# A new order of a step, and of its PSUM pairs, in a two-layer convolution kernel on eight cores

## The chip, the cores and the metric

The kernel runs on the eight cores of one Trainium2 chip. Each core takes 4 of the 32 images and works alone; no core talks to another. The metric is the device time in microseconds (us) of the slowest core.

## The reference, cut to what matters

```python
def gn(v):   # 32 groups of 2 channels, over the whole image; no weights
    ...
# layer 0: 3x3 convolution with the signs of its weights
x = x + conv3x3(gn(x), sign(w0) * alpha)
# layer 1
h = einsum('oc,bchw->bohw', w_in, gn(x))         # 64 -> 256 channels
h = irfft2(rfft2(h in patches of 8x8) * filt)    # a filter on each 8x8 patch
h = depthwise_conv3x3(h, w_dw)
x1, x2 = split(h)
x = x + einsum('oc,bchw->bohw', w_out, gelu(x1) * x2)
# x: (32, 64, 112, 112) float32
```

## The kernel before

**Tiling.** Two images make a pair that fills the 128 partitions (2 x 64 channels); a core has two pairs, called image 0 and image 1 here (`n` in the code). An image is cut into 14 strips of 8 rows. The work of the second layer on a strip is cut into patches of 8x8: blocks of two patches, 7 blocks a strip.

**What happens to a strip.** For layer 0, ScalarE normalises it (`strip32`, `strip16`), GpSimd makes the low half of the split into two float16 numbers (`low_strip`), four DMAs of SP's queue fold the halves into the ring `S` (`fold`), TensorE runs nine taps (`convolution`, 3.6 us) and VectorE adds the result to `X` (`convolved`) and takes its statistics (`stats_1`). For layer 1: ScalarE normalises the strip into patches (`normalise_patches`), TensorE transposes them (`transposed`), ScalarE evicts (`pixels`), TensorE transforms (`forward_transform`), ScalarE evicts (`spectrum`). TensorE widens to 256 channels in four groups of blocks (`widened`, groups 0 to 3, group 3 being half as wide), VectorE multiplies by the filter (`filtered`). TensorE evaluates each group at nodes (`evaluated`, seven of them), VectorE multiplies by the taps (`weighted` 0 to 6, into a ring of three buffers `v32`), ScalarE makes the high half (`high_nodes`) and GpSimd the low half (`low_nodes`). TensorE interpolates back in three thirds of the width, each for two halves of the channels (`interpolated(third, half)`). VectorE adds what the strip above left over (`carried0`, `carried1`), ScalarE applies the gelu (`gelu`) and keeps the lower edge (`keep0`, `keep1`), VectorE multiplies the halves (`gated`), TensorE projects (`projected`), and VectorE adds the result to `X` (`residual`), from which SP stores it.

**Stages.** At first all of layer 0 is done for image 0, and a part for image 1, while inputs load. From about 121 us on the kernel goes in steps, one for each strip: step `t` of image `n` is `image(n, ...)`'s loop in each engine's program. In it strip `t` is transformed (`front`), strip `t-1` is widened, filtered and evaluated (`MID`; its running number is `i`), strip `t-2` interpolated and gated (`up`), strip `t-3` projected (`done`). Step `t=1` of image 0 also convolves three strips of image 1 (`fill`), the steps `t=10` to `12` two each (`conv`); the strips that these need are normalised and split in the steps `t=9` to `11` (`NORM_STEPS`). At `t=13` the statistics of image 1 are closed (`groups_1`, `shift_1`). One step without `front` and a tail follow image 1.

**What sets the order.** Each engine works its own list in the order in which the program writes it, and semaphores join the lists. PSUM's eight banks are four pairs, `SLOT[0]` to `SLOT[3]`; every product of a step is written to a pair that the text names, and TensorE waits, ahead of it, for whoever empties that pair. So the order of a step and the table of pairs are one thing, written by hand in the five `image` functions (`pool` L503, `act` L615, `dve` L822, `pe` L1055). Waits that the prediction speaks of: `high_nodes(0)`, `(2)` and `(4)` wait for interpolations of the strip before, as `v_hi` and `v_lo` exist once (`FREED_BY`); `weighted(k)` waits for `low_nodes(k-3)`, by the ring; `convolution(j)` waits for the fold of strip `j+1`; `normalise_patches` and all of ScalarE's work go strictly in order.

Of the kernel before, what the change touches and what calls it, by code (L numbers as in the profile page):

```python
# [99 lines left out]
def build(nc, x, conv_w, alpha, w_in, w_dw, filt, w_out, forward, pick, pair, apart, identity, nodes, taps, ext, out):  # L100
# [71 lines left out]
    with ctx:  # L172
# [67 lines left out]
        FILL_BANKS = (SLOT[3], SLOT[2], SLOT[2])  # L240
        Y_SLOT = {(0, 0): 2, (0, 1): 0, (1, 0): 2, (1, 1): 3, (2, 0): 2, (2, 1): 2}
# [4 lines left out]
        def y_of(b, s, third, half):  # L246

            bank = SLOT[1] if (b, s) == LAST and (third, half) == (2, 1) else SLOT[Y_SLOT[third, half]]
            return PS[:, bank:bank + IMGS, 0:EXT * YC].rearrange("p i (r c) -> p i r c", c=YC)
# [225 lines left out]
        def _(pool):  # L475
# [61 lines left out]
        def _(act):  # L537
# [75 lines left out]
            def image(n, prev, front, more):  # L613

                for t in range(0 if n else 1, STRIPS if front else MID):  # L615
# [20 lines left out]
                    high_nodes(b, s, 1)  # L636
                    if len(strips) > 1:
                        strip32(n + 1, strips[1])
                        strip16(n + 1, strips[1])
                    high_nodes(b, s, 2)  # L640
                    if up:
                        gelu(*up, 2)
                        keep0(*up, 2)
                    high_nodes(b, s, 3)
                    if up:
                        keep1(*up, 1)
                    if front:
# [9 lines left out]
                    high_nodes(b, s, 5)  # L657
                    high_nodes(b, s, 6)
# [30 lines left out]
        def _(dve):  # L689
# [137 lines left out]
            def image(n, prev, front, more):  # L827

                for t in range(0 if n else 1, STRIPS if front else MID):
# [5 lines left out]
                    filtered(b, s, 0, SLOT[0])  # L835
                    if up:
                        carried0(*up, 0)
                    filtered(b, s, 1, SLOT[1])
                    if done:
                        residual(*done, SLOT[3])  # L840
                    if more and t == GROUP1_STEP:
                        groups_1(n + 1)
                    if fill:
                        stats_1(n + 1, FILL[0] - 1)
                        convolved(n + 1, FILL[0], FILL_BANKS[0])
                    weighted(b, s, 0, SLOT[0])
                    weighted(b, s, 1, SLOT[2])
                    filtered(b, s, 3, SLOT[1])
# [3 lines left out]
                    if conv:  # L852
                        first, second = conv_strips(t)
                        convolved(n + 1, first, SLOT[3])
                        stats_1(n + 1, first)
# [4 lines left out]
                    if conv:  # L860
                        convolved(n + 1, second, SLOT[0])
                    if fill:
                        stats_1(n + 1, FILL[0])
                        convolved(n + 1, FILL[1], FILL_BANKS[1])
                    filtered(b, s, 2, SLOT[1])
                    weighted(b, s, 2, SLOT[3])
# [14 lines left out]
                    if fill:  # L881
                        convolved(n + 1, FILL[2], FILL_BANKS[2])
                        stats_1(n + 1, FILL[2])
                    weighted(b, s, 5, SLOT[1])
                    if more and t == GROUP1_STEP - 1:
                        channels_1(n + 1)
                    weighted(b, s, 6, SLOT[3])
# [55 lines left out]
            for q in range(2):  # L943
                residual(b, s, SLOT[0], q)

        @block.tensor
        def _(pe):
# [108 lines left out]
            def image(n, prev, front, more):  # L1056

                for t in range(0 if n else 1, STRIPS if front else MID):
# [6 lines left out]
                    widened(b, s, 0, SLOT[0])  # L1065
                    if i:
                        pe.wait_ge(dve_v, NV * i - 1)
                    else:
                        pe.wait_ge(dve_conv, STRIPS + FILL[0] - 1)
                    widened(b, s, 1, SLOT[1])  # L1070
                    if up:
                        if i > 1:
                            pe.wait_ge(*gate_kept((i - 2) // STRIPS, (i - 2) % STRIPS, 2))
                        else:
                            pe.wait_ge(dve_conv, STRIPS + EARLY)
                        interpolated(*up, 0, 0)
                    if i:
                        pe.wait_ge(dve_v, NV * i)
                    if more and t == GROUP1_STEP:
# [3 lines left out]
                    if fill:  # L1083
                        convolution(n + 1, FILL[0], FILL_BANKS[0])
                    pe.wait_ge(dve_hf, 4 * i + 1)
                    evaluated(b, s, 0, SLOT[0])
# [13 lines left out]
                    pe.wait_ge(dve_hf, 4 * i + 2)  # L1100
                    widened(b, s, 3, SLOT[1])
                    if up:
                        pe.wait_ge(dve_v, NV * i + 1)
                        interpolated(*up, 0, 1)
                    if conv:
                        first, second = conv_strips(t)
                        pe.wait_ge(act_xT, n * STRIPS + t + 1)
                        convolution(n + 1, first, SLOT[3])
                        pe.wait_ge(*gate_kept(*up, 0))
                        convolution(n + 1, second, SLOT[0])  # L1110
                    pe.wait_ge(dve_v, NV * i + 2)
                    if up:
                        interpolated(*up, 1, 0)
                    if fill:
                        convolution(n + 1, FILL[1], FILL_BANKS[1])
                    pe.wait_ge(dve_hf, 4 * i + 3)
                    widened(b, s, 2, SLOT[1])
                    if conv:
# [111 lines left out]
```

## Time and profile before

| | us |
|---|---|
| median of 3 runs | 670.24 (669.81 to 672.68) |
| profiled execution | 669.77 |
| its span on the slowest core | 667.7 (659.8 to 667.7 over the cores) |
| TensorE, VectorE busy | 599.0, 576.1 |
| GpSimd, ScalarE busy | 465.1, 414.9 |
| granted TensorE clock, mean of core 0 | 0.992 of full speed |

The page gives busy time by engine, and 40 slices of the span. Matmuls are pipelined and their ends are modelled, so that a busy TensorE is not TensorE at its peak. The chain of waits follows the work that ended last backwards, at each step to what released it. The windows give the busy time of each engine in a stretch; a stretch that begins and ends with the same operation of two successive steps gives one step.

### The profile page before, as it was taken

To read this page: it belongs to the slowest core of one execution; us is meant where nothing else is said; L and a number is where in the kernel's file an instruction comes from. 1 tells how busy PE (TensorE), PEld (TensorE's weight loads), DVE (VectorE), ACT (ScalarE), POOL (GpSimd) and SP (SyncE) were. 2 spreads that over 40 slices of the span, in tenths; PEclk is the share of its full clock that TensorE was granted. 3 is DMA by queue.
4 is the path that set the end of the run, shared out by engine and by line. 5 is a ranking of instruction groups with operands and counts; after the bars stand their busy time and mean duration, and the time that the engine had idled before them with its cause. 6 is when DMAs were issued, how large, how long until landed. Compare 5 with 4: busy or idle time off the path is not lost.

```text
span 667.7 us, 26419 instructions; the slowest of 8 cores (659.8 to 667.7 us)
## 1 busy us (share of the span) xinstructions
PE 599.0 (90%) x11784; PEld 369.5 (55%) x11784; DVE 576.1 (86%) x747; ACT 414.9 (62%) x576; POOL 465.1 (70%) x233
## 2 busy tenths in 40 slices
PE   0239999999999999899999899999999999999984
PEld 0125766556666555556566465556666666665642
DVE  4776876788999999878788999999999999999994
ACT  0125655447777777876465576677777777767752
POOL 0024543378888888695684688888888888788884
PEclk9998999999999999989999999999999999999999
DMA  8896754210000030120310000000000000000001
GB/s 265 283 240 182 197 122 100 57 30 4 26 30 30 31 140 30 44 72 16 86 44 3 29 30 30 34 27 30 30 31 30 29 6 29 30 30 31 30 29 60
DMA packets 17543, 43.17 MB, mean 65 GB/s; under 512 B 3254, under 2 KB 11288, under 8 KB 17432
## 3 DMA queue, kind: packets, MB, share of 16 engines
q1 hardware_dynamic: 17432, 41.50, 20.9%
q8 instruction: 93, 1.52, 0.9%
q14 instruction: 18, 0.15, 0.1%
HBM read 15.57 MB, written 12.85 MB: 43 GB/s over the span
## 4 chain that ended last, share of the span: by engine, by line
PE 40%; DVE 22%; POOL 15%; issue 8%; DMA 7%; ACT 5%; SPq 1%; DVEq 0%; ACTq 0%; POOLq 0%
POOL v_lo L500 14%; PE PS L1022 13%; PE PS L976 11%; DVE v L792 9%; PE PS L1039 7%; DVE hf L782 6%; PE PS L1008 6%; DMA S<-halves 4%; ACT v_hi L587 3%; DMA X<-in_x 3%; DVE X L775 2%; PE PS L1052 1%; POOL halves L494 1%; PE PS L997 1%; DVE PS L802 1%
## 5 line engine op out<-in xcount | busy, mean ns | idle before, releaser
L500 POOL TENSOR_TENSOR v_lo<-v,v_hi 128x1024 f16<-128x1024 f32 x196 | 415.1, 2141 | 111.5 <-ACT v_hi L587 111.4
L792 DVE TENSOR_TENSOR v<-PS,smul 128x1024 f32<-128x1024 f32 x196 | 233.3, 1216 | 13.3 <-POOL v_lo L500 10.5
L587 ACT ACTIVATE v_hi<-v 128x1024 f16<-128x1024 f32 x196 | 204.0, 1054 | 52.5 <-PE PS L1039 47.4
L1022 PE MATMUL PS<-hf,c_nodes 64*64 64x512 f32 (+1 forms) x1792 | 189.4, 548 | 1.1 <-DVE hf L782 1.1
L1039 PEld LDWEIGHTS PS<-c_ext,v_hi 64*128 64x128 f16 x3360 | 99.5, 93 | 47.9 <-DVE v L792 37.1
L1039 PE MATMUL PS<-c_ext,v_hi 64*128 64x60 f16 (+2 forms) x3360 | 111.1, 186 | 15.7 <-DVE v L792 8.4
L782 DVE TENSOR_TENSOR hf<-PS,mult 128x1024 f32<-128x1024 f32 (+1 forms) x112 | 120.8, 1081 | 1.2 <-PE PS L1008 1.2
L976 PE MATMUL PS<-S,csign 128*64 128x448 f16 (+2 forms) x1068 | 104.0, 355 | 13.6 <-DMA S<-halves 12.9
L1022 PEld LDWEIGHTS PS<-hf,c_nodes 64*64 64x64 f32 x1792 | 60.6, 132 | 97.4 <-issue 42.2
L1039 PE MATMUL PS<-c_ext,v_lo 64*128 64x60 f16 (+2 forms) x3360 | 110.4, 185 | 1.7 <-issue 1.7
L1008 PE MATMUL PS<-win_sb,xf 64*128 64x256 f32 x784 | 107.0, 396 | 1.3 <-DVE v L792 1.3
L1039 PEld LDWEIGHTS PS<-c_ext,v_lo 64*128 64x128 f16 x3360 | 98.4, 93 | 6.2 <-issue 1.9
L976 PEld LDWEIGHTS PS<-S,csign 128*64 128x64 f16 x1068 | 64.6, 114 | 51.7 <-issue 15.5
L494 POOL TENSOR_TENSOR halves<-n,halves 128x896 f16<-128x896 f32 x26 | 47.6, 1832 | 47.1 <-ACT halves L552 47.1
L1008 PEld LDWEIGHTS PS<-win_sb,xf 64*128 64x128 f32 x784 | 68.3, 187 | 19.8 <-issue 6.1
L824 DVE TENSOR_TENSOR g<-PS,gel 128x608 f32<-128x608 f32 (+2 forms) x84 | 66.2, 788 | 9.3 <-PE PS L1039 1.1
L600 ACT ACTIVATE gel<-PS 128x608 f32<-128x608 f32 (+2 forms) x84 | 56.4, 671 | 21.9 <-DVE PS L802 21.9
L567 ACT ACTIVATE xT<-PS 128x896 f32<-128x896 f32 x28 | 25.7, 917 | 67.3 <-PE PS L987 67.3
L552 ACT ACTIVATE halves<-X,norm 128x896 f16<-128x896 f32 x28 | 31.5, 1129 | 55.9 <-DVE norm L717 28.2
L757 DVE SCALAR_TENSOR_TENSOR X<-PS,alpha_sb,X 128x896 f32<-128x896 f32 x28 | 32.2, 1149 | 30.5 <-PE PS L976 30.2
L1052 PE MATMUL PS<-g,wout_sb 128*64 128x448 f32 (+2 forms) x224 | 49.5, 559 | 0.9 <-DVE v L792 0.5
L997 PE MATMUL PS<-c_fwd,xT 64*128 64x64 f32 x784 | 49.3, 274 | 0.0
(50 smaller groups left out, 395.2 us busy)
## 6 DMA issues: line engine op xcount, KB each, us to landing
S<-halves SPq DMA_DIRECT2D x104, 114.0 KB, 2.3
X<-in_x SPq DMA_DIRECT2D x12, 896.0 KB, 9.9
out_x<-X SPq DMA_DIRECT2D x23, 448.0 KB, 2.6
X<-in_x SPq DMA_DIRECT2D x4, 448.0 KB, 13.5
out_x<-X SPq DMA_DIRECT2D x3, 392.0 KB, 3.0
out_x<-X SPq DMA_DIRECT2D x2, 504.0 KB, 3.1
S<-halves SPq DMA_DIRECT2D x4, 228.0 KB, 4.1
hf<-in_x SPq DMA_DIRECT2D x1, 896.0 KB, 6.9
```

Of the source, the lines that this page charges most:

```text
L500: nc.gpsimd.tensor_tensor(v_of(v_lo, at), v32_of(b, s, at), v_of(v_hi, at), ALU.subtract).then_inc(pool_vlo, 1)
L587: nc.scalar.activation(v_of(v_hi, at), v32_of(b, s, at), ACT.Copy).then_inc(act_vhi, 1)
L600: nc.scalar.activation(gel[:, unit % 2, :, r0:r1, :], y_of(b, s, third, 0)[:, :, r0:r1, :], ACT.Gelu).then_inc(act_y0, 1)
L782: nc.vector.tensor_tensor(hf[:, :, k0:k1, :], PS[:, bank:bank + 2, 0:(k1 - k0) * C2].rearrange("p i (k c) -> p i k c", c=C2), mult[:].unsq ...
L792: nc.vector.tensor_tensor(v32[:, v_buf(b, s, at)], PS[:, bank:bank + 2, :].rearrange("p i (k c) -> p i k c", c=C2), smul[:].unsqueeze(1).u ...
L824: nc.vector.tensor_tensor(g[:, :, r0:r1, third * YC:(third + 1) * YC], y_of(b, s, third, 1)[:, :, r0:r1, :], gel[:, unit % 2, :, r0:r1, :] ...
L976: last = nc.tensor.matmul(PS[r * C:(r + 1) * C, bank + h, i0 * W:(i0 + m) * W], csign[:, tap, :], S[:, r, row:row + m, 1 + dx:1 + dx + W], ...
L997: last = nc.tensor.matmul(PS[:, bank + patch, k * P * P:(k + 1) * P * P], xT[own, k, :], c_fwd[own, own], start=True, stop=True)
L1008: last = nc.tensor.matmul(PS[:, bank + r, (k - k0) * C2:(k - k0 + 1) * C2], xf[half, k, :], win_sb[half, :], start=True, stop=True)
L1022: last = nc.tensor.matmul(PS[img * 64:(img + 1) * 64, bank + patch, col:col + (k1 - k0) * C2], c_nodes[own, which * 64:(which + 1) * 64], ...
L1039: last = nc.tensor.matmul(y_of(b, s, third, half)[:, img, :, col - third * YC:end - third * YC], v[rows, j % 2, j // 2 % 2, j // 4, half * ...
L1052: last = nc.tensor.matmul(PS[img * C:(img + 1) * C, bank + q, 0:(r1 - r0) * HALF_W], wout_sb[:], g[:, img, r0:r1, 1 + q * HALF_W:1 + (q + ...
```

## The change

No operation is added or left out. The order of a step changes on four engines, and with it the pairs:

- TensorE: `widened(3)` runs ahead of `projected`; `interpolated(0,1)` comes ahead of `widened(2)` and `interpolated(1,0)`, and these run ahead of the two convolutions of a `conv` step instead of behind them; evaluations stand in pairs, (0, 1) and (2, 3), and `evaluated(4)` behind `interpolated(1,1)` and `(2,0)`; in the fill step the third convolution stands ahead of `evaluated(4)`. `widened(0)` and `projected` share a pair, so `projected` waits for `filtered(0)`.
- VectorE: `filtered(3)` ahead of `residual`; `convolved(first)` and its statistics ahead of `filtered(2)`, `convolved(second)` behind it; `gated(1)` ahead of `weighted(4)`.
- ScalarE: both strips of a step in one piece behind `gelu(1)`; `gelu(2)` behind `high_nodes(3)`; `normalise_patches` last.
- GpSimd: a step's `low_strip` calls last, behind `low_nodes(6)`; `rstd_1` waits for image 0's last `normalise_patches`.
- The tail behind the last step has its own table (`Y_LAST`).

The diff, cut to the order:

```diff
-        FILL_BANKS = (SLOT[3], SLOT[2], SLOT[2])
-        Y_SLOT = {(0, 0): 2, (0, 1): 0, (1, 0): 2, (1, 1): 3, (2, 0): 2, (2, 1): 2}
+        Y_SLOT = {(0, 0): 2, (0, 1): 0, (1, 0): 3, (1, 1): 1, (2, 0): 3, (2, 1): 1}
+        Y_LAST = {(0, 0): 2, (0, 1): 0, (1, 0): 1, (1, 1): 3, (2, 0): 2, (2, 1): 0}
...
 # GpSimd
                     if more and t == GROUP1_STEP:
+                        pool.wait_ge(act_xn, (n + 1) * STRIPS)
                         rstd_1(n + 1)
...
-                    for at in range(1, 4):
+                    for at in range(1, NV):
                         low_nodes(b, s, at)
-                    if strips:
-                        low_strip(n + 1, strips[0])
-                    low_nodes(b, s, 4)
-                    low_nodes(b, s, 5)
-                    if len(strips) > 1:
-                        low_strip(n + 1, strips[1])
-                    low_nodes(b, s, 6)
+                    for j in strips:
+                        low_strip(n + 1, j)
...
 # ScalarE
-                    if strips:
-                        strip32(n + 1, strips[0])
-                        strip16(n + 1, strips[0])
+                    high_nodes(b, s, 1)
                     if up:
                         gelu(*up, 1)
                         keep0(*up, 1)
-                    high_nodes(b, s, 1)
-                    if len(strips) > 1:
-                        strip32(n + 1, strips[1])
-                        strip16(n + 1, strips[1])
+                    for j in strips:
+                        strip32(n + 1, j)
+                        strip16(n + 1, j)
                     high_nodes(b, s, 2)
-                    if up:
+                    high_nodes(b, s, 3)
+                    if up:
+                        keep1(*up, 1)
                         gelu(*up, 2)
                         keep0(*up, 2)
-                    high_nodes(b, s, 3)
-                    if up:
-                        keep1(*up, 1)
                     if front:
                         spectrum(n, t, SLOT[0])
                     if up:
                         keep1(*up, 2)
-                    high_nodes(b, s, 4)
+                    for at in range(4, NV):
+                        high_nodes(b, s, at)
                     if front:
                         ... normalise_patches
-                    high_nodes(b, s, 5)
-                    high_nodes(b, s, 6)
...
 # VectorE
-                    filtered(b, s, 0, SLOT[0])
+                    filtered(b, s, 0, SLOT[3])
                     if up:
                         carried0(*up, 0)
                     filtered(b, s, 1, SLOT[1])
+                    filtered(b, s, 3, SLOT[0])
                     if done:
                         residual(*done, SLOT[3])
...
                     weighted(b, s, 1, SLOT[2])
-                    filtered(b, s, 3, SLOT[1])
                     if up:
                         carried1(*up, 0)
                         gated(*up, 0)
+                    if more and t == GROUP1_STEP:
+                        shift_1(n + 1)
+                    if up:
+                        carried0(*up, 1)
                     if conv:
                         first, second = conv_strips(t)
-                        convolved(n + 1, first, SLOT[3])
+                        convolved(n + 1, first, SLOT[2])
                         stats_1(n + 1, first)
...
-                    if conv:
-                        convolved(n + 1, second, SLOT[0])
...
                     filtered(b, s, 2, SLOT[1])
+                    if conv:
+                        convolved(n + 1, second, SLOT[3])
...
                         carried0(*up, 2)
+                        gated(*up, 1)
...
-                    weighted(b, s, 4, SLOT[1])
-                    if up:
-                        gated(*up, 1)
+                    weighted(b, s, 4, SLOT[2])
...
```

TensorE's step as it stands behind the change (the waits that the text names are kept):

```python
if i > 1: pe.wait_ge(act_y0, y_free((i - 2) // STRIPS, (i - 2) % STRIPS, 2))
widened(b, s, 0, SLOT[3])
if i > 1: pe.wait_ge(*gate_kept((i - 2) // STRIPS, (i - 2) % STRIPS, 2))
widened(b, s, 1, SLOT[1])
if up: interpolated(*up, 0, 0)              # behind dve_v, NV * i - 1
widened(b, s, 3, SLOT[0])                   # behind dve_v, NV * i
pe.wait_ge(dve_hf, 4 * i + 1)               # filtered(0)
...
if done: projected(*done, SLOT[3])
if fill: convolution(n + 1, FILL[0], SLOT[3])
evaluated(b, s, 0, SLOT[1])                 # behind dve_hf, 4 * i + 2
evaluated(b, s, 1, SLOT[2])                 # behind act_y0, y_free(*up, 0)
if front: transposed(n, t, SLOT[3])
if up: interpolated(*up, 0, 1)              # behind dve_hf, 4 * i + 3
widened(b, s, 2, SLOT[1])                   # behind dve_v, NV * i + 1
if up: interpolated(*up, 1, 0)              # behind act_xT
if fill: convolution(n + 1, FILL[1], SLOT[3])
pe.wait_ge(dve_v, NV * i + 2)               # weighted(1)
if conv:
    convolution(n + 1, first, SLOT[2])
    pe.wait_ge(act_y0, y_free(*up, 1))
    convolution(n + 1, second, SLOT[3])
    pe.wait_ge(dve_conv, (n + 1) * STRIPS + first + 1)
evaluated(b, s, 2, SLOT[2])
evaluated(b, s, 3, SLOT[0])                 # behind gate_kept(*up, 0)
if fill: convolution(n + 1, FILL[2], SLOT[3])
if up:
    interpolated(*up, 1, 1)                 # behind dve_hf, 4 * i + 4
    interpolated(*up, 2, 0)                 # behind y_free(*up, 1), or convolved(second)
evaluated(b, s, 4, SLOT[2])                 # behind dve_v, NV * i + 3
if front: forward_transform(n, t, SLOT[0])  # behind dve_v, NV * i + 4
if up: interpolated(*up, 2, 1)              # behind gate_kept(*up, 1)
evaluated(b, s, 5, SLOT[2])                 # behind dve_v, NV * i + 5
evaluated(b, s, 6, SLOT[0])                 # behind act_xf
```

## Rows read from the trace of the kernel before

**Rows 1.** The page: busy time and share of each engine.

```profile
PE 599.0 (90%) x11784; PEld 369.5 (55%) x11784; DVE 576.1 (86%) x747; ACT 414.9 (62%) x576; POOL 465.1 (70%) x233
```

**Rows 2.** Windows by stage: length, busy us (instructions) by engine, clock, DMA share, GB/s.

```profile
122.05:146.44 24.39, 23.45 (x260) 13.74 (x258) 19.79 (x23) 10.28 (x11) 11.63 (x6) 1.00 0.12 27
269.31:290.15 20.84, 18.12 (x365) 10.82 (x358) 16.93 (x22) 16.61 (x24) 15.46 (x9) 0.92 0.11 35
290.15:316.05 25.90, 25.17 (x462) 15.19 (x460) 21.27 (x28) 16.44 (x23) 18.10 (x9) 1.00 0.21 56
316.05:341.17 25.12, 24.64 (x470) 14.87 (x468) 21.15 (x29) 14.82 (x22) 18.37 (x10) 1.00 0.22 58
341.17:366.90 25.73, 25.15 (x496) 15.14 (x492) 21.91 (x29) 13.53 (x21) 16.54 (x9) 1.00 0.10 30
387.13:635.45 248.32, 243.45 (x5365) 151.14 (x5358) 234.73 (x291) 177.85 (x260) 207.69 (x99) 1.00 0.08 29
635.45:653.15 17.70, 14.18 (x348) 7.43 (x340) 16.84 (x23) 10.26 (x16) 14.80 (x8) 1.00 0.08 28
```

**Rows 3.** Chain of waits of a plain step: start, us, what.

```profile
478.95 2.35 DVE v L792 x2
...
481.35 0.71 PE PS L1039 x40
...
486.56 1.07 ACT v_hi L587
...
487.70 4.26 POOL v_lo L500 x2
```

**Rows 4.** Windows: one plain step, columns as in rows 2.

```profile
475.70:493.40 17.70, 17.29 (x389) 10.70 (x382) 16.82 (x22) 12.83 (x20) 14.79 (x8) 1.00 0.08 29
```

**Rows 5.** Timeline of GpSimd: strip 11's low half, and five subtractions.

```profile
314.37 1.83 POOL L494 TENSOR_TENSOR halves<-n,halves 128x896 f16<-128x896 f32 x1
...
469.98 10.54 POOL L500 TENSOR_TENSOR v_lo<-v,v_hi 128x1024 f16<-128x1024 f32 x5 [0.35 <-ACT v_hi L587]
```

**Rows 6.** The page's groups: pixels; busy us, mean ns, idle before.

```profile
L567 ACT ACTIVATE xT<-PS 128x896 f32<-128x896 f32 x28 | 25.7, 917 | 67.3 <-PE PS L987 67.3
```

**Rows 7.** Chain of waits, convolution step t=11.

```profile
316.73 1.69 PE PS L1052 x8
...
318.41 1.88 PE PS L1022 x16
...
320.29 0.58 PE PS L987 x14
...
321.90 7.06 PE PS L976 x84
...
330.55 2.74 PE PS L1022 x24
```

**Rows 8.** Chain of waits, fill step: low half, fold, convolution.

```profile
133.01 1.80 POOL halves L494
...
135.33 2.29 DMA S<-halves
...
137.75 3.63 PE PS L976 x36
```

**Rows 9.** Timeline of VectorE, t=11: weighted(2) and (3).

```profile
332.06 2.35 DVE L792 TENSOR_TENSOR v<-PS,smul 128x1024 f32<-128x1024 f32 x2
```

**Rows 10.** Waits of step t=9: us in total, times, longest.

```profile
PEld PS L1039 <- ACT carry L605: 2.4, 1, 2.4
```

**Rows 11.** Windows: slices behind that wait, columns as in rows 2.

```profile
284.00:285.00 1.00, 0.24 (x12) 0.24 (x14) 1.00 (x2) 1.00 (x3) 0.97 (x1) 0.68 0.00 0
...
285.00:286.00 1.00, 1.00 (x40) 0.92 (x38) 0.26 (x2) 1.00 (x3) 1.00 (x1) 0.50 0.00 0
...
287.00:288.00 1.00, 1.00 (x12) 0.34 (x8) 0.67 (x2) 0.42 (x2) 1.00 (x1) 0.61 0.02 8
```

**Rows 12.** Timeline of TensorE: evaluated(5) and (6) in these slices.

```profile
285.83 2.89 PE L1022 MATMUL PS<-hf,c_nodes 64*64 64x512 f32 x24
```

More of the change, by code:

```diff
@@ L246, in y_of @@
         def y_of(b, s, third, half):
-            bank = SLOT[1] if (b, s) == LAST and (third, half) == (2, 1) else SLOT[Y_SLOT[third, half]]
+            bank = SLOT[(Y_LAST if (b, s) == LAST else Y_SLOT)[third, half]]
             return PS[:, bank:bank + IMGS, 0:EXT * YC].rearrange("p i (r c) -> p i r c", c=YC)
@@ L646, in image @@
                         keep1(*up, 1)
+                        gelu(*up, 2)
+                        keep0(*up, 2)
                     if front:
@@ L844, in image @@
                         stats_1(n + 1, FILL[0] - 1)
-                        convolved(n + 1, FILL[0], FILL_BANKS[0])
-                    weighted(b, s, 0, SLOT[0])
+                        convolved(n + 1, FILL[0], SLOT[3])
+                    weighted(b, s, 0, SLOT[1])
                     weighted(b, s, 1, SLOT[2])
-                    filtered(b, s, 3, SLOT[1])
                     if up:
@@ L860, in image @@
                     if conv:
-                        convolved(n + 1, second, SLOT[0])
+                        first, second = conv_strips(t)
+                        convolved(n + 1, first, SLOT[2])
+                        stats_1(n + 1, first)
                     if fill:
                         stats_1(n + 1, FILL[0])
-                        convolved(n + 1, FILL[1], FILL_BANKS[1])
                     filtered(b, s, 2, SLOT[1])
-                    weighted(b, s, 2, SLOT[3])
+                    if conv:
+                        convolved(n + 1, second, SLOT[3])
+                    if fill:
+                        convolved(n + 1, FILL[1], SLOT[3])
+                    weighted(b, s, 2, SLOT[2])
                     weighted(b, s, 3, SLOT[0])
@@ L881, in image @@
                     if fill:
[L882 removed]
+                        convolved(n + 1, FILL[2], SLOT[3])
                         stats_1(n + 1, FILL[2])
[L884 removed]
+                    weighted(b, s, 5, SLOT[2])
                     if more and t == GROUP1_STEP - 1:
                         channels_1(n + 1)
[L887 removed]
+                    weighted(b, s, 6, SLOT[0])
             def weights():
@@ L1064, in image @@
                     fill = more and t == FILL_STEP
[L1065 to L1068, printed above, removed]
+                    if i > 1:
+                        pe.wait_ge(act_y0, y_free((i - 2) // STRIPS, (i - 2) % STRIPS, 2))
+                    elif i:
+                        pe.wait_ge(dve_conv, STRIPS + EARLY)
+                    widened(b, s, 0, SLOT[3])
+                    if i > 1:
+                        pe.wait_ge(*gate_kept((i - 2) // STRIPS, (i - 2) % STRIPS, 2))
+                    elif not i:
                         pe.wait_ge(dve_conv, STRIPS + FILL[0] - 1)
@@ L1071, in image @@
                     if up:
[L1072 to L1075, printed above, removed]
+                        pe.wait_ge(dve_v, NV * i - 1)
                         interpolated(*up, 0, 0)
@@ L1083, in image @@
                     if fill:
-                        convolution(n + 1, FILL[0], FILL_BANKS[0])
-                    pe.wait_ge(dve_hf, 4 * i + 1)
-                    evaluated(b, s, 0, SLOT[0])
+                        convolution(n + 1, FILL[0], SLOT[3])
+                    pe.wait_ge(dve_hf, 4 * i + 2)
+                    evaluated(b, s, 0, SLOT[1])
                     if up:
@@ L1099, in image @@
                         transposed(n, t, SLOT[3])
-                    pe.wait_ge(dve_hf, 4 * i + 2)
-                    widened(b, s, 3, SLOT[1])
                     if up:
-                        pe.wait_ge(dve_v, NV * i + 1)
+                        pe.wait_ge(dve_hf, 4 * i + 3)
                         interpolated(*up, 0, 1)
-                    if conv:
-                        first, second = conv_strips(t)
+                    pe.wait_ge(dve_v, NV * i + 1)
+                    widened(b, s, 2, SLOT[1])
+                    if front:
                         pe.wait_ge(act_xT, n * STRIPS + t + 1)
[L1108 to L1111, printed above, removed]
                     if up:
@@ L1195, in _ @@
             interpolated(b, s, 1, 1)
+            pe.wait_ge(act_y0, y_free(b, s, 0))
+            interpolated(b, s, 2, 0)
+            pe.wait_ge(*gate_kept(b, s, 0))
+            interpolated(b, s, 2, 1)
             pe.wait_ge(act_y0, y_free(b, s, 1))
-            interpolated(b, s, 2, 0)
-            interpolated(b, s, 2, 1)
-            projected(b, s, SLOT[0], (0,), 2)
-            projected(b, s, SLOT[0], (1,), 3)
+            projected(b, s, SLOT[1], (0,), 2)
+            projected(b, s, SLOT[1], (1,), 3)
 def kernel(x, L0_conv_weight, L0_conv_alpha, L1_conv_w_in, L1_conv_w_dw, L1_conv_fft_filt, L1_conv_w_out):
```

56 lines of the change are left out of this document (25 added, 31 removed).

## The prediction, made before the changed kernel ran

> **What bounds the kernel now.** I read the page's busy shares first: TensorE 90%, VectorE 86%, GpSimd 70%, ScalarE 62% [rows 1]. No engine is full, so the share by itself decides nothing, and I cut the span at the starts of filtered(0), the first VectorE operation of a step [rows 2]. Four kinds of stretch appear. The fill step (t=1 of image 0) takes 24.39 us. The plain steps take 17.70: t=3 to 8 of image 0, and the fourteen of image 1, which together take 248.32 (17.74 each), twenty in all. Step t=9, whose ScalarE and GpSimd also make two strips for image 1, takes 20.84. The three steps with convolutions (t=10 to 12) take 25.90, 25.12 and 25.73. The rest of this text prices one step of each kind.
>
> In a plain step I read the chain of waits [rows 3]. It goes round all four engines: weighted(0) and (1) on VectorE, then TensorE (interpolated(1,0) starts at 481.35, the moment weighted(1) has emptied its pair, and widened(2), evaluated(2) to (4) and interpolated(1,1) follow), then ScalarE's high_nodes(2) at 486.56, two of GpSimd's subtractions (4.26 from 487.70), and behind them weighted(6) on VectorE, which leads to the next filtered(0). The reader is to see that this loop, and no engine, is 17.7 us long. The window of one plain step says what each engine would need alone: TensorE 17.29, VectorE 16.82, GpSimd 14.79, ScalarE 12.83 of 17.70 [rows 4]. So an order without stalls could save 0.41 us a step, and not more while TensorE's work is what it is.
>
> Times below are counted from a step's filtered(0), called f0. Sums are made against the profiled execution, 669.77 us; the median of the runs is 0.47 above it.
>
> **Plain steps.** No instruction is added or removed; the order and the pairs change. evaluated(2) now waits for weighted(1) directly and no longer behind interpolated(1,0) and widened(2), so the loop of [rows 3] loses some 1.7 us of TensorE work and drops below 17. What is late next? I followed the new waits round. GpSimd's loop: transposed 0.6, ScalarE's pixels 0.9 and high_nodes(0) 1.1, four subtractions 8.4 (10.54 for five [rows 5]), weighted(6) 1.1, filtered(0) 1.2, then the new wait of projected for filtered(0), projected 1.7, evaluated(0) and (1) 1.9, and transposed again: with the hand-overs, 17.2 us [rows 3, 5 to 7]. TensorE's own 17.29 is a hair above that. So a plain step comes to about 17.3: minus 0.41, times 20, is minus 8.2 us. The bounds: nothing, if one more loop of 17.7 is there that I overlooked; not below the 17.29 that TensorE is busy, plus or minus 0.05 for the modelled ends of its matmuls. Nothing excludes a small loss, but a step of over 17.7 would need a loop longer than any that I find. I take 0.41, as two loops end near it. normalise_patches at the end of ScalarE's step delays gelu(0) by about 0.6; evaluated(1), which waits for that, has 1 us to spare.
>
> One rule speaks against that floor. TensorE's weight loads are busy for 10.70 of the 17.70 us [rows 4]. The Trainium skill (Perfetto Trace Analysis, section Identifying the Most-Contended Engine) says that matmul busy time is not a good measure of TensorE's room, and that the busy share of the weight loads is one. By that rule TensorE has 40% to spare, VectorE's 16.82 is the floor, and a plain step could save 0.88; it is the third rival below.
>
> **Convolution steps.** Here the change moves GpSimd's low_strip, which makes the low halves of the strips for the next step's convolutions, behind all seven low_nodes. Today it stands between them: strip 11's runs at 314.37, before step t=11 has begun (f0 at 316.05) [rows 2, 5], and the convolutions start at 321.90 without a wait [rows 7]. In the new order low_nodes(4) waits for high_nodes(4), which on ScalarE stands behind keep1(2), and that waits for the last gate, 2.2 us ahead of the next f0. So: minus 2.2, keep1 0.3 and high_nodes 1.1 with hand-overs, three subtractions 6.3, low_strip 1.83 [rows 5] gives f0 + 7.3 for the first strip. From a low_strip's end to the convolution that reads the folded strip were 2.94 us (134.81 to 137.75, a landing of 2.29 in it [rows 8]). So the first convolution can't start before f0 + 10.2, in t=10, 11 and 12 alike. TensorE, which has done interpolated(1,0) and widened(2) by then, is there at about f0 + 7.6. It stands for 2.6 us, in order, with both convolutions and everything else behind it; VectorE stands too, since convolved(first) comes ahead of filtered(2) there.
>
> The price, for t=11: today evaluated(2) starts at f0 + 14.5 (330.55), weighted(2) 1.5 later (332.06), and 9.1 after that the next step begins [rows 2, 7, 9]. In the new order evaluated(2) starts at 10.2 + 7.1 (two convolutions) + 0.1 = f0 + 17.4; weighted(2) 1.2 later, behind convolved(second); and the same 9.1 of VectorE work follows: 27.7 instead of 25.12, plus 2.6. t=12 gets the same. t=10 already pays for a late fold today (25.90), and there the sum is 27.4, plus 1.5. Rounded sum: plus 7.0 (the three terms give 6.7; strip pairs that land together take longer than one alone). Bounds: if the wait were hidden, the VectorE sum of these steps is 25.0, so about minus 2 for the three; if each landing took 1.2 us more, as two folds in flight may, plus 3.6 on top.
>
> The wait has a second cost. In step t=9 TensorE stands for 2.4 us behind ScalarE's strips; behind that the granted clock is 0.68, 0.50, 0.50 (286 to 287 as 285 to 286) and 0.61 in four successive slices, so 1.2 GHz instead of 2.4 for a while, and evaluated(5) and (6) take 2.89 instead of 1.88 [rows 7, 10 to 12]. Between 0.9 us (these two evaluations) and 1.7 (all full-speed time lost in the four slices) go with one such pause. The new pauses are as long, and a convolution follows that does nothing but stream. I take 1.3 each, 3.9 for three steps: plus 10.9 with the 7.0. The bounds are 0 and 1.7 each.
>
> SP's queue: a step's store stands ahead of its folds, so the store of t=10 now waits behind strip 10's fold, some 5 us; nothing reads dma_out between t=8 and the end. ScalarE's strips of t=10 wait for folds until f0 + 12, before high_nodes(2), which waits for interpolated(1,1) until well after that: free.
>
> **Fill step.** Today evaluated(2) to (4) run ahead of the third convolution, which waits for strip 8's fold and starts at 137.75 [rows 8]. In the new order evaluated(4) stands behind that convolution, and pixels, high_nodes(0) and with them low_strip come 0.65 later: start at 138.4, end at 142.0, then evaluated(4), weighted(4), convolved, statistics and weighted(5) and (6) in a row, about 6.7: the next f0 at 148.7 instead of 146.44, plus 2.3. TensorE pauses for 2.4 us ahead of that convolution, so the clock's 1.3 comes on top: plus 3.6. Bounds 1.5 and 4.0.
>
> **Step t=9.** ScalarE now makes both strips in one piece ahead of high_nodes(2) (4.1 us); GpSimd's third and fourth subtractions and so weighted(6) come some 2.9 late: 20.2, and a pause of 2.8 us ahead of interpolated(2,1) that costs 1 in the clock: 21.2, plus 0.4 (bounds minus 0.6, plus 1).
>
> **Rest.** The last step has no transform (635.45 to 653.15, 17.70 [rows 2]); without it VectorE's 16.8 to 17.0 binds: minus 0.75. The tail's new pairs, t=2, and t=13, whose VectorE work is unchanged, I cost at nothing (plus or minus 1 together): GpSimd's last subtraction still sets the tail.
>
> Sum: minus 8.2, plus 10.9, plus 3.6, plus 0.4, minus 0.75 = plus 5.95: 675.7 in the profiled execution, 676.2 as a median.
>
> **Rivals.** First, the pauses don't lower the clock: for it, the steps of the trace have only the one such pause, and one case is thin evidence; against it, the new pauses are rather longer than that one. Then 3.9 + 1.3 + 1 go: 670.0. Second, on the faster side: strip folds are there when TensorE comes for them. It decides at f0 + 7.6: a low_strip that ends before f0 + 4.7 costs no wait. It would need high_nodes(4) to run 2.6 us earlier than the gate allows; against it is ScalarE's fixed order. Then the three steps give minus 2 instead of plus 10.9: 663.3. Third, the floor of a plain step is VectorE's 16.82 and not TensorE's 17.29: 20 times 0.47 less, 666.8. Against it: two evaluations take their 1.88 us as sixteen matmuls in a row [rows 7], so their time is work and not waiting. Fourth, the change does nothing for plain steps, since another loop of 17.7 closes: 684.4. For it: GpSimd's loop, TensorE and VectorE lie within 0.5 us of each other, and every step has some hand-over that I may have undercounted.
>
> **Numbers.** 0.60 for the forecast, 0.18, 0.09, 0.04 and 0.09 for the rivals in order. The range of 668 to 682 takes in the first rival and the bounds of landing and clock, and leaves out the second, the third in part and most of the fourth. Half a per cent (3.4 us) is about what a measurement of this kernel can tell from no change. Slower by more: the forecast but for its low edge (0.57) and the fourth, 0.66. Within: the first rival, the forecast's edge and some of the third, 0.23. Faster: 0.11.
>
> **What would show it.** In the profile after: plain steps of 17.3 between two filtered(0); in t=10 to 12 a TensorE idle of 2.4 to 2.8 us before the first convolution, released by the fold's DMA, and a granted clock of about 0.5 behind it; filtered(0) of t=13 some 10 us later than the plain steps before would put it. If convolutions start without a wait, the second step of the argument is wrong; if plain steps stay at 17.7, the first.

## The result, and the profile after

The changed kernel takes 675.99 us (median of 12 runs) where the kernel before, beside it, takes 670.37: a ratio of 1.0070, 95% interval 1.0051 to 1.0089. The ratio is that of the fast runs alone; one of the twelve, of 738.88 us, was slow, with a lower clock on one die. The changed kernel is slower, and the forecast of 676.2 is met. The profiled execution took 675.36; its span of 673.4 is that of core 4, and core 5, the first to end, needed 663.5.

The page's busy shares after hardly differ from [rows 1]:

```profile
PE 605.3 (90%) x11784; PEld 370.7 (55%) x11784; DVE 573.8 (85%) x747; ACT 416.1 (62%) x576; POOL 464.1 (69%) x233
```

The work is the same and TensorE's busy time grew by 6.3 us. Most of that is a matter of its clock: core 5, which kept it in the fill and convolution steps, has TensorE busy for 597.7. The windows by stage show where. These are core 4's, columns as in [rows 2]: the fill step, t=9, t=10, t=11, t=12, the fourteen steps of image 1, and one plain step:

```profile
121.18:149.29 28.11, 25.73 (x272) 14.46 (x270) 19.69 (x24) 9.84 (x10) 12.24 (x6) 0.94 0.10 22
270.27:291.56 21.29, 18.73 (x380) 10.89 (x378) 16.97 (x22) 16.77 (x25) 15.63 (x8) 0.92 0.12 36
291.56:318.81 27.25, 25.25 (x474) 16.14 (x471) 21.30 (x28) 16.77 (x23) 17.54 (x10) 1.00 0.20 53
318.81:349.33 30.52, 27.35 (x479) 16.72 (x473) 21.11 (x28) 14.89 (x22) 18.30 (x10) 0.89 0.18 48
349.33:378.87 29.54, 26.29 (x496) 16.18 (x488) 21.81 (x30) 12.90 (x20) 17.36 (x9) 0.94 0.08 26
398.49:642.35 243.86, 243.63 (x5352) 149.10 (x5350) 233.60 (x290) 178.61 (x261) 206.89 (x99) 1.00 0.08 29
456.00:473.40 17.40, 17.40 (x390) 10.65 (x388) 16.79 (x22) 12.86 (x19) 14.54 (x7) 1.00 0.07 24
```

Against [rows 2] and [rows 4] the plain step falls from 17.70 to 17.40 and image 1 from 248.32 to 243.86. The fill step grows by 3.7, t=10 to 12 together by 10.6 (87.31 against 76.75). In the fill step and in t=10 to 12, wherever the clock is below 1.00, the length is well above what the same step takes on a core that kept its clock. (In t=9 the clock fell on all eight cores.) Core 5 kept it in these four steps; they are, same columns:

```profile
116.31:142.88 26.57, 24.22 (x272) 13.98 (x270) 19.69 (x24) 9.85 (x10) 12.25 (x6) 1.00 0.11 25
285.16:313.03 27.87, 25.24 (x473) 16.21 (x470) 21.29 (x28) 16.72 (x23) 17.50 (x10) 1.00 0.19 52
313.03:340.62 27.59, 24.54 (x479) 15.93 (x472) 21.11 (x29) 14.90 (x22) 18.32 (x10) 1.00 0.20 53
340.62:368.82 28.20, 24.95 (x496) 16.08 (x488) 21.81 (x30) 12.90 (x20) 17.36 (x9) 1.00 0.09 27
```

So the losses come in two layers. A bare wait costs every core: 2.2 in the fill step and 6.9 (83.66 less 76.75) in the three convolution steps. A lower clock comes on top on some cores only: on core 4, 1.5 in the fill step, 2.9 in t=11, 1.3 in t=12, nothing in t=10.

The wait is seen in the chain of waits of t=11 on core 4 (start, us, what):

```profile
317.98 6.34 POOL v_lo L500 x3
324.32 1.80 POOL halves L494
...
326.63 2.55 DMA S<-halves
...
329.32 6.46 PE PS L967 x42
335.80 1.16 DVE X L748
```

Three subtractions, the low half, its fold, the convolution (967 is the line of its matmuls in the new file) and then VectorE's convolved: one row of hand-overs from GpSimd to VectorE. In [rows 7] no fold was in the chain. The waits view of the same window (engine and line, waited for, us in total, times, longest) has both sides of it:

```profile
DVE X L748 <- PE PS L967: 9.1, 1, 9.1
...
PE PS L967 <- DMA S<-halves: 3.0, 1, 3.0
```

The clock behind the wait is in slices of 1 us of core 4, columns as in [rows 2]:

```profile
327.00:328.00 1.00, 0.00 (x0) 0.00 (x0) 0.00 (x0) 1.00 (x2) 1.00 (x2) 1.00 0.61 147
328.00:329.00 1.00, 0.00 (x0) 0.00 (x0) 0.00 (x0) 1.00 (x3) 1.00 (x1) 0.65 0.86 195
329.00:330.00 1.00, 0.68 (x4) 0.42 (x6) 0.00 (x0) 1.00 (x2) 1.00 (x2) 0.50 0.80 181
...
334.00:335.00 1.00, 1.00 (x11) 0.62 (x8) 0.00 (x0) 0.00 (x0) 0.00 (x0) 0.50 0.01 2
335.00:336.00 1.00, 1.00 (x18) 0.73 (x16) 0.20 (x1) 0.00 (x0) 0.00 (x0) 0.94 0.00 0
```

TensorE stands still, the granted clock goes from 1.00 to 0.50 (1.2 GHz) before it starts again, and it stays there through the whole first convolution. On core 5 the same 42 matmuls, after almost the same wait (2.9), ran at a clock of 1.00, in 3.65 us instead of 6.46. Its chain:

```profile
318.55 1.80 POOL halves L494
...
320.86 2.42 DMA S<-halves
...
323.42 3.65 PE PS L967 x42
```

In a plain step the chain of waits, which went round four engines in [rows 3], now holds TensorE alone (window 452 to 472 of core 4, shares by line, then two of its pieces):

```profile
by line: PE PS L1013 38.3%; PE PS L999 19.7%; PE PS L1030 16.7%; PE PS L1043 15.9%; PE PS L988 8.5%; PE PS L978 2.9%
...
453.82 1.88 PE PS L1013 x16
...
462.39 1.71 PE PS L988 x28
```

### The profile page after: what moved, and what is told of

Same layout as the page of the kernel before. It is cut to its first block, busy times and chain, and to the rows that moved or that the text cites. A ratio compares the mean times of both kernels' runs of the same rounds, so it can differ in the third digit from the quotient of the medians.

```text
span 673.4 us, 26477 instructions; the slowest of 8 cores (663.5 to 673.4 us)
## 1 busy us (share of the span) xinstructions
PE 605.3 (90%) x11784; PEld 370.7 (55%) x11784; DVE 573.8 (85%) x747; ACT 416.1 (62%) x576; POOL 464.1 (69%) x233
## 4 chain that ended last, share of the span: by engine, by line
PE 69%; DVE 9%; DMA 7%; POOL 5%; issue 4%; ACT 3%; SPq 1%; POOLq 0%; DVEq 0%; ACTq 0%
PE PS L1013 22%; PE PS L999 11%; PE PS L967 11%; PE PS L1030 11%; PE PS L1043 6%; PE PS L988 6%; POOL v_lo L500 4%; DMA S<-halves 4%; DMA X<-in_x 3%; DVE v L783 3%; PE PS L978 2%; POOL halves L494 2%; DVE hf L773 2%; DVE bn L756 1%; DVE X L748 1%
## 5 line engine op out<-in xcount | busy, mean ns | idle before, releaser
L1013 PE MATMUL PS<-hf,c_nodes 64*64 64x512 f32 (+1 forms) x1792 | 196.1, 552 | 1.3 <-DVE hf L773 1.3
L967 PE MATMUL PS<-S,csign 128*64 128x448 f16 (+2 forms) x1068 | 109.1, 367 | 21.4 <-DMA S<-halves 21.2
L1030 PEld LDWEIGHTS PS<-c_ext,v_hi 64*128 64x128 f16 x3360 | 103.0, 94 | 34.7 <-DVE hf L773 19.4
L773 DVE TENSOR_TENSOR hf<-PS,mult 128x1024 f32<-128x1024 f32 (+1 forms) x112 | 118.5, 1081 | 0.2 <-PE PS L999 0.2
L967 PEld LDWEIGHTS PS<-S,csign 128*64 128x64 f16 x1068 | 68.2, 118 | 61.0 <-issue 29.5
L1013 PEld LDWEIGHTS PS<-hf,c_nodes 64*64 64x64 f32 x1792 | 57.5, 133 | 77.4 <-issue 30.0
L748 DVE SCALAR_TENSOR_TENSOR X<-PS,alpha_sb,X 128x896 f32<-128x896 f32 x28 | 32.2, 1150 | 43.5 <-PE PS L967 43.2
L988 PEld LDWEIGHTS PS<-c_fwd,xT 64*128 64x128 f32 x784 | 46.0, 188 | 22.3 <-DVE v L783 21.1
```

The costliest lines, as they stand in the source:

```text
L773: nc.vector.tensor_tensor(hf[:, :, k0:k1, :], PS[:, bank:bank + 2, 0:(k1 - k0) * C2].rearrange("p i (k c) -> p i k c", c=C2), mult[:].unsq ...
L967: last = nc.tensor.matmul(PS[r * C:(r + 1) * C, bank + h, i0 * W:(i0 + m) * W], csign[:, tap, :], S[:, r, row:row + m, 1 + dx:1 + dx + W], ...
L988: last = nc.tensor.matmul(PS[:, bank + patch, k * P * P:(k + 1) * P * P], xT[own, k, :], c_fwd[own, own], start=True, stop=True)
L1013: last = nc.tensor.matmul(PS[img * 64:(img + 1) * 64, bank + patch, col:col + (k1 - k0) * C2], c_nodes[own, which * 64:(which + 1) * 64], ...
L1030: last = nc.tensor.matmul(y_of(b, s, third, half)[:, img, :, col - third * YC:end - third * YC], v[rows, j % 2, j // 2 % 2, j // 4, half * ...
```

## The experiments

All ratios are to the kernel before, timed on the same chip.

**low_mid: the strips' low halves back among the subtractions.** All else of the change stays.

```diff
-                    for at in range(1, NV):
+                    for at in range(1, 4):
                         low_nodes(b, s, at)
                     for j in strips:
                         low_strip(n + 1, j)
+                    for at in range(4, NV):
+                        low_nodes(b, s, at)
```

> The changed kernel with one order undone: GpSimd's low_strip calls of steps t=9 to 11 stand behind low_nodes(3) again (both in one piece), not behind low_nodes(6). Theory (the fold's wait): a strip's low half is then ready at about f0 + 1 and f0 + 3 of the convolution step, its fold at f0 + 4 to f0 + 6, ahead of the f0 + 7.6 at which TensorE comes, so the wait before the first convolution goes, and with it the low clock behind it: t=10 to 12 fall from 27.2 to 30.5 us (by core) to 25.0, 25.0 and 25.9 on all cores, plain steps stay at 17.4, and the median goes from 676 to 666 to 668, ratio to the kernel before 0.993 to 0.997. Rival (the order of the convolution step itself, with convolved(first) ahead of filtered(2) and the convolutions behind widened(2), is what costs): the three steps stay at 27 or more and the median at 674 or more.

Measured: 664.48 us, ratio 0.9918 (0.9888 to 0.9948), somewhat faster than expected, as t=11 and t=12 are shorter than the 25.0 and 25.9 put down for them. t=10 to 12 (windows of core 2, the other cores alike):

```profile
289.42:314.59 25.17, 25.17 (x473) 15.21 (x471) 21.29 (x27) 16.68 (x23) 18.25 (x10) 1.00 0.22 57
314.59:339.25 24.66, 24.48 (x480) 14.86 (x474) 21.19 (x29) 14.91 (x22) 18.30 (x10) 1.00 0.23 59
339.25:364.58 25.33, 24.86 (x496) 15.04 (x487) 21.80 (x29) 12.90 (x20) 15.99 (x8) 1.00 0.10 30
```

The three steps take 75.16 instead of core 4's 87.31, at full clock; plain steps stay at 17.4. This one move on GpSimd is why the change is slower: without it the rest is a gain of 0.8%.

**before_low_last: that move alone, in the kernel before.** The kernel before with both low_strip calls behind low_nodes(6).

```diff
-                    if strips:
-                        low_strip(n + 1, strips[0])
                     low_nodes(b, s, 4)
                     low_nodes(b, s, 5)
-                    if len(strips) > 1:
-                        low_strip(n + 1, strips[1])
                     low_nodes(b, s, 6)
+                    for j in strips:
+                        low_strip(n + 1, j)
```

> The kernel before with one part of the change alone: low_strip behind low_nodes(6). Theory (the fold's wait): low_nodes(6) ends at f0 + 5.1 of the next step (480.52 against 475.47 in its trace), the first low half at f0 + 6.9, and its convolution can start at f0 + 9.8 instead of f0 + 5.9; t=10, 11 and 12 grow from 25.9, 25.1 and 25.7 us to 29.3, 29.1 and 29.7, and to as much as 1.7 more each where the granted clock falls behind the pause; median 681 to 686, ratio 1.017 to 1.024. Rival (the new order of TensorE and VectorE in these steps is what costs): they stay within 1 us of what they were, and the ratio is 1.000 within 0.003.

Measured: 688.13 us, ratio 1.0274 (1.0253 to 1.0296), more than expected. t=11 on core 5, window and wait:

```profile
319.39:351.56 32.17, 27.31 (x470) 16.59 (x468) 21.15 (x28) 14.93 (x22) 18.36 (x10) 0.89 0.16 46
```

```profile
PE PS L971 <- DMA S<-halves: 4.4, 1, 4.4
```

In the old order TensorE comes to the convolution earlier, so the same late fold makes it stand for 4.4 instead of 3.0. After that pause the clock fell on every core, in t=11 and in t=12; t=11 took 31.0 to 32.2 on the eight cores, where the changed kernel's t=11 took 27.6 to 30.5.

**fill_eval: evaluated(4) of the fill step ahead of the third convolution again.**

```diff
                     if fill:
+                        pe.wait_ge(dve_v, NV * i + 3)
+                        evaluated(b, s, 4, SLOT[2])
                         pe.wait_ge(dve_conv, (n + 1) * STRIPS + FILL[1] + 1)
                         convolution(n + 1, FILL[2], SLOT[3])
...
-                    pe.wait_ge(dve_v, NV * i + 3)
-                    evaluated(b, s, 4, SLOT[2])
+                    if not fill:
+                        pe.wait_ge(dve_v, NV * i + 3)
+                        evaluated(b, s, 4, SLOT[2])
```

> The changed kernel with evaluated(4) of the fill step ahead of the third convolution again. Theory: weighted(4) no longer waits for that convolution, so the fill step falls from 26.6 us (28.1 on the cores whose clock fell) to 25.0, 24.4 as before plus the 0.65 by which strip 8's low half is later, and the pause ahead of the convolution is 1.5 us instead of 2.4, too short to lower the clock: minus 1.6 to minus 3 in all, median 673 to 674.5. Rival (the fill step is longer since everything ahead of the third convolution is later): it stays at 26 or more and the median at 675.5 or more.

Measured: 672.07 us, ratio 1.0023 (1.0007 to 1.0040), about 1 us below the range expected. The fill step (core 1):

```profile
124.82:149.72 24.90, 23.65 (x258) 13.47 (x256) 19.79 (x24) 9.85 (x10) 11.63 (x6) 1.00 0.12 27
```

It takes 24.90 on all cores and keeps its clock: the evaluation behind the convolution cost most of what the fill step had lost (24.39 in the kernel before), and the pause ahead of the convolution falls from 2.3 us to 0.7.

**warm: TensorE kept busy through the wait.** Nine matmuls on constants, into the pair that the convolution then overwrites, ahead of the third convolution of the fill step and the first one of t=10 to 12. The folds come as late as before.

```diff
+            def keep_warm(bank, count):
+                for _ in range(count):
+                    nc.tensor.matmul(PS[0:C, bank, 0:512], csign[:, 0, :],
+                                     csign[:].rearrange("p t o -> p (t o)")[:, 0:512], ...)
...
+                        keep_warm(SLOT[2], WARM)
                         convolution(n + 1, first, SLOT[2])
...
+                        keep_warm(SLOT[3], WARM)
                         convolution(n + 1, FILL[2], SLOT[3])
```

> The changed kernel with nine extra matmuls (128x64 weights, 512 columns, some 2 us) into a PSUM pair that the next convolution overwrites, ahead of the third convolution of the fill step and of the first one of each convolution step: TensorE works through most of the pause. They add nothing to the result. Theory (a pause lowers the clock, by chance of where it falls, and the slowest core has drawn it more often): no step of any core is longer than the shortest of its kind now (26.6, 27.2, 27.7, 28.2 us within 0.4), the spans of the cores lie closer together, and the median falls by 3 to 4.5 us, to 671.5 to 673. Rival (the differences between cores come from the landing of the folds): the long steps stay on some cores, and the median stays within 1 us of 676.

Measured: 672.64 us, ratio 1.0028 (1.0011 to 1.0045). Core 6, fill step and t=11:

```profile
121.29:147.80 26.51, 26.27 (x281) 14.40 (x279) 19.69 (x23) 9.84 (x10) 12.25 (x6) 1.00 0.10 23
318.93:347.27 28.34, 26.59 (x487) 15.85 (x481) 21.11 (x28) 15.01 (x22) 18.32 (x10) 1.00 0.19 52
```

The clock is 1.00 in these stages on all cores, the fill step 26.5 everywhere, t=12 28.1 everywhere: the lengths of core 5 above, which needed no such help. Step t=9, which got no extra matmuls, lost its clock on seven of the eight cores of the same execution. That the clock falls because TensorE stands idle is shown by this, and it is worth about 3 us of the kernel's time (675.99 to 672.64; 2.8 by the two ratios). t=11 still varies from 27.7 to 28.5, at a clock of 1.00 throughout. That is the fold's landing: strip 11's low half ends 7.3 after the step's start on every core, the first convolution starts 10.5 to 11.3 after it, and the step ends 17.2 after that on all eight.

**no_lo: less TensorE work in the plain step.** The changed kernel without the products with v_lo, which are part of the result: half of interpolated's matmuls.

```diff
-                    for v in (v_hi, v_lo):
+                    for v in (v_hi,):
```

> The changed kernel with all products of v_lo left out of the interpolations (half of their matmuls; the result loses the low half of v, everything else is computed and waited for as before). It takes some 1.75 us of TensorE's work out of a step and nothing from the other engines. Theory (TensorE's work is what a plain step lasts, and GpSimd's loop through projected lies close below): plain steps fall from 17.4 us to the 17.2 of that loop, and not further. Rival A (that loop was counted too long, VectorE is next): they fall to 16.8. Rival B (some wait and not TensorE's work makes up the 17.4): they stay. By the rule that the weight loads' busy share tells TensorE's room they should stay, or fall only with whatever else binds.

Measured: 670.51 us in the profiled execution, and plain steps of 17.16 (image 1 of core 0):

```profile
397.28:637.47 240.19, 229.93 (x3674) 125.09 (x3672) 233.50 (x290) 179.91 (x261) 206.82 (x99) 1.00 0.08 29
```

TensorE is busy for 0.98 less in a step (243.63 less 229.93, by 14; 1.75 had been expected), and only 0.26 of the step (243.86 less 240.19, by 14) comes off. The next bound stands at once behind TensorE. The chain of a step then has VectorE's operations in it and, ahead of weighted(6), GpSimd's subtractions:

```profile
464.82 6.34 POOL v_lo L500 x3
471.16 1.20 DVE v L783
```

VectorE is busy for 233.50 of 240.19, so GpSimd's loop and VectorE's own work lie here within half a microsecond a step; which of the two binds is not told apart by this run.

**before_half_low: the old order with its loop cut.** The kernel before, with half of the columns of low_nodes(2) left out: the loop of [rows 3] loses some 1 us of GpSimd, TensorE's order and work are untouched.

```diff
-                nc.gpsimd.tensor_tensor(v_of(v_lo, at), v32_of(b, s, at), v_of(v_hi, at), ALU.subtract)...
+                cols = slice(0, HC if at == 2 and (b, s) > (0, 0) else C2)
+                nc.gpsimd.tensor_tensor(v_of(v_lo, at)[..., cols], v32_of(b, s, at)[..., cols], ...)
```

> The kernel before with half the columns left out of one of GpSimd's seven subtractions, low_nodes(2) (half of that v_lo is stale from the first strip; the rest is computed as before). It takes 1.0 us out of the loop of rows 3 and no work from TensorE. Theory (that loop of four engines is what a plain step of the kernel before lasts): plain steps fall from 17.7 us to TensorE's own 17.3 to 17.4, and the whole by some 6 us to 664. Rival (TensorE's work lasts 17.7 there, and the order of its work is what the change gained): they stay at 17.7.

Measured: 664.26 us in its one run, and plain steps of 17.3. One of them on core 5, and its chain of waits by line, which is TensorE alone as in the changed kernel, with one piece of it:

```profile
490.21:507.53 17.32, 17.30 (x384) 10.78 (x382) 16.82 (x23) 12.78 (x21) 13.92 (x8) 1.00 0.08 31
```

```profile
by line: PE PS L1024 37.5%; PE PS L1010 21.0%; PE PS L1041 20.3%; PE PS L1054 9.7%; PE PS L999 9.2%; PE PS L989 3.4%; issue 0.1%
...
501.76 1.59 PE PS L999 x28
```

So GpSimd was in the loop that bound the kernel before, and TensorE's 17.3 is the floor behind it. The changed kernel stands on the same floor, 0.1 higher: the same matmuls take 17.40 in its order. Part of that is seen at forward, 1.71 for its 28 matmuls (line 988 above) and 1.59 here; which neighbour costs it that was not tried.

**best and best_spread: what is left of the change without its losses.** best is low_mid and fill_eval together. best_spread also moves ScalarE's first strip ahead of pixels, so that strips no longer stand in one piece before high_nodes(2):

```diff
                         gelu(*up, 0)
                         keep0(*up, 0)
+                    for j in strips[:1]:
+                        strip32(n + 1, j)
+                        strip16(n + 1, j)
                     if front:
                         pixels(n, t, SLOT[3])
...
-                    for j in strips:
+                    for j in strips[1:]:
```

> The changed kernel with low_strip behind low_nodes(3) and with evaluated(4) of the fill step ahead of the third convolution, two orders undone at once. Theory (the two waits are separate): the fill step is 24.9 us, t=10 to 12 are 25.2, 24.7 and 25.3, plain steps 17.4; the gains add up, 664.5 minus some 2.5 to 4: median 660.5 to 662, ratio to the kernel before 0.985 to 0.988. Rival (the time saved in the fill step is given back in a wait behind it): 664 or more.

> The same, and ScalarE's first strip of a step (strip32 and strip16, 2.1 us) stands between keep0(0) and pixels, where ScalarE waits for TensorE some 2.5 us, and only the second behind gelu(1). Theory (in t=9 both strips in one piece ahead of high_nodes(2) make GpSimd's third and fourth subtractions late): t=9 falls from 21.3 us (22.3 where the clock fell) to 18.5 to 19.2, the pause of TensorE there to under 1 us, and the clock stays up; median 2 to 3.5 us below the run beside it, 657.5 to 659.5. Rival (t=9 is bound by GpSimd's 18.5 us of work and the strips behind low_nodes(3)): it stays above 20 us and the median within 1 us of the run beside it.

Measured: best 660.72 us, ratio 0.9848 (0.9822 to 0.9875); best_spread 657.70 us, ratio 0.9807 (0.9783 to 0.9830), faster than both kernels. Step t=9, first best (core 3), then best_spread (core 3):

```profile
264.80:286.92 22.12, 19.56 (x381) 11.34 (x378) 17.06 (x23) 16.86 (x25) 17.05 (x9) 0.85 0.12 36
```

```profile
262.47:280.91 18.44, 17.92 (x396) 10.77 (x394) 16.78 (x22) 16.60 (x24) 15.44 (x8) 1.00 0.13 42
```

With the strips apart, t=9 takes 18.44 on all cores at full clock, where it took 20.5 to 22.6 in best and 20.84 in the kernel before [rows 2] (20.2 to 22.0 over its cores).

## Why the prediction came out as it did

**The late low half: right in place, and nearly in size.** The prediction had strip 11's low half end at f0 + 7.3, the convolution start at f0 + 10.2 and TensorE wait for 2.6. Measured in t=11 on core 4 (f0 318.81): 326.12 is f0 + 7.3, 329.32 is f0 + 10.5, and the wait is 3.0 (in t=10 it is 2.0, in t=12 2.8). The bare price of plus 7.0 for the three steps is plus 6.9 on core 5. low_mid and before_low_last show from both sides that the move of low_strip is the cause.

**The fill step: right.** Plus 2.3 without the clock, measured plus 2.2 on core 5; plus 3.6 with it, measured plus 3.7 on core 4.

**The clock: it does fall behind such pauses, but not behind each, and the term was mis-sized.** The prediction put 1.3 on every pause. Of the 32 new pauses, of 1.8 to 3.0 us, four on each of eight cores, seven lowered the clock: the fill step's on two cores (1 and 4), t=11's on two (3 and 4), t=12's on three (0, 4 and 6), t=10's on none. The other 25 cost nothing beyond the wait, and these seven 1.3 to 2.9 each. The bound of 1.7 was too low for one of them, core 4's t=11, where the clock stayed down for a whole convolution (6.46 for 3.65).

The trace of the kernel before could have told this, on cores that the prediction did not read. The pause of t=9 in [rows 10] is there on all eight, and TensorE stands equally long on cores 3 and 5, 2.3 us. Their t=9, columns as in [rows 2]:

```profile
267.21:289.21 22.00, 19.27 (x360) 11.20 (x353) 17.10 (x22) 17.72 (x25) 16.60 (x9) 0.84 0.11 35
```

```profile
267.02:287.23 20.21, 17.47 (x384) 10.49 (x378) 16.94 (x23) 16.39 (x24) 14.81 (x8) 1.00 0.12 37
```

So one pause cost nothing on core 5, 0.6 on five cores and 1.7 to 1.8 on cores 1 and 3. (The lower of the prediction's two figures for it, 0.9, is 1.0 by its own rows: 2.89 less 1.88.)

That the sum came out is in part luck. The time is that of the slowest core: core 4 met three of the four falls and paid 5.8 against core 5's lengths, where the prediction had 5.2 for four equal ones. Over the eight cores the mean span rose by only 3.5 (663.9 to 667.4), the slowest by 5.7. The first rival, no lower clock in these steps, came true on core 5, with a span of 663.5. Of the 9.9 us between the two, 4.9 stand already where their loops begin (121.18 against 116.31), and the other 5.0 arise in these four steps.

**Plain steps: the bound right, the gain mis-sized.** TensorE is the bound, as said; GpSimd's loop was put at 17.2, and with TensorE's work cut (no_lo) a step takes 17.16, though whether that loop or VectorE binds there is open. But minus 0.41 a step was worked out from TensorE's busy time in the old order; the new order makes the same work 0.1 longer, so the step gives minus 0.30 and image 1 minus 0.32 (248.32 less 243.86, by 14), some 6.3 in all instead of 8.2. The third rival falls: plain steps end at 17.40 and not at VectorE's 16.8, and a cut of TensorE's work alone (no_lo) shortens them. The weight loads are busy for 10.65 of the 17.40. By the Trainium skill (Perfetto Trace Analysis, section Identifying the Most-Contended Engine), which judges TensorE's room by that share, some 40% would be left. The trace of this case disagrees, since matmuls fill 17.40 of 17.40 and the chain holds nothing else. The fourth rival, that plain steps stay at 17.7, falls as well.

**Step t=9** took plus 0.45 on core 4 (predicted plus 0.4), against core 0 of the kernel before; the clock falls there in both. best_spread shows that this step pays for ScalarE's strips made in one piece, as the prediction said.

**The rest was priced too small a gain.** On core 4, t=13 went from 20.23 to 19.62 (minus 0.6, priced at nothing), and the last step with the tail from 32.2 to 31.0 (minus 1.2, priced at minus 0.75); the loop also began 0.9 earlier (121.18 against 122.05). The last is luck and not the change: over the eight cores the loop begins between 115 and 122 us in either kernel. These 2 us beyond the prediction make up for the 1.9 that plain steps gave less. The span grew by 5.7 and the prediction said 5.95: the sum is nearer than its terms.

## What to carry to other kernels

When an engine's work feeds a transfer, count from its new place to the consumer's turn in its own order (here: end of low half + 2.9 us against TensorE's arrival); moved to the end of a step, it cost here about twice what the reordering around it gained (11.5 us against 6.2), and the profile of the kernel before has all the rows for that. Price a pause of TensorE twice, once bare and once with a lower clock behind it; look at the same pause on all eight cores before taking a figure from one; and expect the slowest of eight cores to draw the second. And where one loop closes over four engines, look how near the next floor is before pricing a gain: here TensorE's own work left 0.3 to 0.4 us a step to win.

## What had not been expected of the hardware

Pauses of the same length do not lower the clock alike. In t=11 of the changed kernel cores 0, 2 and 6 ran on at 1.00 after 3.0 us and core 5 after 2.9, while core 3 fell after 2.9 and core 4 after 3.0, to 0.50 for over 6 us. The fill step's pause of 2.3 to 2.4 lowered it on two cores of the changed kernel and on four of low_mid, where that step is the same. After 4.4 us (before_low_last) no core kept its clock in t=11. And the same matmuls in another order made a plain step of 17.40 instead of 17.32 us, with hardly a gap on TensorE in either.
